# Attention and gated projection: extra steps moved, stores and waits rearranged, idle matmuls dropped, and value products of 512 columns

## The diff under test

Most extra pieces move one or two steps later, and the reciprocals one step earlier. The load of the sums (`DC`) goes ahead of the loads of `ON`. Keys are stored as soon as they are split; queries are stored after the load of the last pair of the running segment has landed. In a step with an extra piece both parts of the value products become one block of 512 columns after the fourth score block. The transposition of the maxima moves to the third score block of its step in pairs 0 and 1. Of the six idle matmuls (`keep_clock`) ahead of pair 0, four go.

```diff
-        for s, kind, n in ((2, "y", 0), (3, "y", 1), (8, "t", 0), (9, "t", 1), (10, "q", 0), (11, "q", 1),
-                           (13, "n", 0), (14, "k", 0), (16, "k", 1), (18, "v", 0), (19, "v", 1),
-                           (21, "r", 0), (24, "r", 1)):
+        for s, kind, n in ((3, "y", 0), (4, "y", 1), (9, "t", 0), (10, "t", 1), (11, "q", 0), (12, "q", 1),
+                           (14, "n", 0), (16, "k", 0), (17, "k", 1), (19, "v", 0), (20, "v", 1),
+                           (22, "r", 0), (26, "r", 1)):
...
-SUMS_STEP, SUMS_AT = 6, [PAIRS, 2 * PAIRS, 3 * PAIRS]
+SUMS_STEP, SUMS_AT = 5, [PAIRS, 2 * PAIRS, 3 * PAIRS]
...
+def turn_at(p, s, j):
+    return s == TURN_STEP and j == (2 if p in FIRST_STEPS else 0) and p + 1 < ALL_PAIRS
...
-            def values(p, s, part):
-                cols = slice(part * VCOLS, (part + 1) * VCOLS)
+            def values(p, s, part, parts=1):
+                cols = slice(part * VCOLS, (part + parts) * VCOLS)
...
-                if part == 1:
+                if part + parts == 2:
                     last.then_inc(pv_done, 1)
...
-                    if s == TURN_STEP and p + 1 < ALL_PAIRS:
-                        turn_maxima(p + 1)
                     rows = [(p + ahead, qt) for ahead, qt in due(p, s) if p + ahead < ALL_PAIRS]
                     for j in range(4):
+                        if turn_at(p, s, j):
+                            turn_maxima(p + 1)
                         scores(p, s, j)
...
-                        if j % 2 == 1:
+                        if extra_at(p, s):
+                            if j == 3:
+                                values_before(p, s, 0, parts=2)
+                        elif j % 2 == 1:
                             values_before(p, s, j // 2)
...
                     maxima(1, qt, hh, kh)
-                keep_clock()
-            for _ in range(3):
-                keep_clock()
+                if qt + 1 < FIRST_AHEAD:
+                    keep_clock()
...
                 nc.gpsimd.tensor_tensor(KB[:, 0, :], KR[:, :], KB[:, 1, :], ALU.subtract).then_inc(k_third, 1)
+                pool.wait_ge(k_third, g + 1)
+                store(g, False)
...
                 pool.wait_ge(q_third, g + 1)
+                before = PAIRS * g - 1
+                pool.wait_ge(ld_st[before % BUFS], 64 * (before // BUFS + 1))
+                store(g, True)
...
                 wait(pool, on_ready, e)
+                heads = slice(H * e, H * (e + 1))
+                pool.dma_start(DC[:, :], os_[heads, :, DH, :].rearrange("h a (k n) -> (h a) k n", n=128))\
+                    .then_inc(dc_loaded, 16)
...
-                pool.dma_start(DC[:, :], os_[heads, :, DH, :].rearrange("h a (k n) -> (h a) k n", n=128))\
-                    .then_inc(dc_loaded, 16)
                 turns(PAIRS * (e + 1) + 1)
...
                 queries2(B + b)
-                store(B + b, True)
-                pool.wait_ge(k_third, B + b + 1)
-                store(B + b, False)
```

More of the change, by code:

```diff
@@ L147, in _number_banks @@
         for s in range(TILES):
-            if s == TURN_STEP and p + 1 < ALL_PAIRS:
-                ST_USE["turn", p + 1] = len(ST_USE)
             for ahead, qt in due(p, s):
@@ L153, in _number_banks @@
             for j in range(4):
+                if turn_at(p, s, j):
+                    ST_USE["turn", p + 1] = len(ST_USE)
                 ST_USE["score", p, s, j] = len(ST_USE)
@@ L537, in values, with values_before @@
                                             stop=(s == TILES - 1 and ends_unit(p)), skip_group_check=True)
-                if part == 1:
+                if part + parts == 2:
                     last.then_inc(pv_done, 1)
-            def values_before(p, s, part):
+            def values_before(p, s, part, parts=1):
                 if s > 0:
-                    values(p, s - 1, part)
+                    values(p, s - 1, part, parts)
                 elif p > 0:
-                    values(p - 1, TILES - 1, part)
+                    values(p - 1, TILES - 1, part, parts)
             def pair(p):
@@ L680, in pair @@
                     step = TILES * p + s
-                    if s == TURN_STEP and p + 1 < ALL_PAIRS:
-                        take_turn(p + 1)
                     for j in range(4):
+                        if turn_at(p, s, j):
+                            take_turn(p + 1)
                         use = ST_USE["score", p, s, j]
```

## The program it belongs to

```python
x = x + attention(layernorm(x), Wq, bq, Wk, bk, Wv, bv, Wo, bo)
n = layernorm(x)
q, k, v = heads(n @ Wq.T + bq), heads(n @ Wk.T + bk), heads(n @ Wv.T + bv)
q = (q / norm(q) + query_embedding) * softplus(temperature)
h = softmax(q @ k.T / sqrt(8)) @ v
gate = ...            # softmax router over h, top 3 of 15, and two shared weights
x = x + (h * gate.sum(-1)) @ Wp.T + bp
```

## Baseline

| what | us |
|---|---|
| median of 3 runs (lowest, highest) | 722.36 (720.71, 723.39) |
| profiled execution, own time | 721.66 |
| its span | 719.9 |
| PE busy | 663.7 (92%) |
| DVE busy | 648.3 (90%) |
| ACT busy | 600.6 (83%) |
| POOL busy | 178.3 (25%) |
| chain that ended last: PE, DVE, DMA | 67%, 19%, 3% |
| value products L535, 4096 instructions, busy | 328.6 |
| idle matmuls L483 ahead of pair 0, on the chain | 3.63 |

### One profiled run, no edit

How to read it: one execution, slowest core, us unless ns; L and a number is a source line. 1 busy time by engine, 2 the same in 40 slices (tenths; PEclk the granted TensorE clock), 3 DMA queues, 4 the chain that set the end, 5 groups by cost and what they waited for, 6 DMA issues and landing times.

```text
span 719.9 us, 16046 instructions
## 1 busy us (share of the span) xinstructions
PE 663.7 (92%) x6500; PEld 191.3 (27%) x6500; DVE 648.3 (90%) x734; ACT 600.6 (83%) x1136; POOL 178.3 (25%) x192
## 2 busy tenths in 40 slices
PE   3589989999999899998999799999999999999993
PEld 1132222222222223322222223332222222222322
DVE  4888999999999887998999787899899999999477
ACT  3455989999999688797999577789899999999890
POOL 4456000000001157880001134894000110000000
PEclk9789999999999999999999899999999999999997
DMA  3515010000002010023102200015101310010021
GB/s 107 185 33 199 24 31 25 30 26 29 28 26 78 20 31 23 17 77 139 32 25 64 56 26 8 24 32 193 38 24 32 89 31 27 28 29 5 7 86 30
DMA packets 22061, 36.20 MB, mean 50 GB/s; under 512 B 5192, under 2 KB 9320, under 8 KB 21988
## 3 DMA queue, kind: packets, MB, share of 16 engines
q1 hardware_dynamic: 18068, 22.14, 10.2%
q0 software_dynamic: 3920, 13.04, 5.3%
HBM read 18.60 MB, written 16.11 MB: 48 GB/s over the span
## 4 chain that ended last, share of the span: by engine, by line
PE 67%; DVE 19%; issue 4%; ACT 4%; DMA 3%; POOL 2%; SPq 1%; DVEq 0%; POOLq 0%; ACTq 0%
PE PV L535 30%; PE ST L520 28%; DVE NM L813 14%; DMA STK<-k_parts 3%; ACT PT L688 3%; PE MX L476 2%; PE ST L591 1%; PE ST L585 1%; ACT E L702 1%; PE MX L591 1%; DVE stats L895 1%; PE ST L501 1%; PE MX L619 1%; PE MX L629 1%; POOL ONN L1178 1%
## 5 line engine op out<-in xcount | busy, mean ns | idle before, releaser
L813 DVE TENSOR_REDUCE NM<-MX 128x1 f32<-128x1024 f32 x512 | 585.5, 1214 | 28.1 <-PE MX L476 26.9
L688 ACT ACTIVATE PT<-ST 128x512 f32<-128x512 f32 x1024 | 555.2, 596 | 59.3 <-PE ST L520 44.1
L535 PE MATMUL PV<-PT,VA 128*32 128x256 f32 x4096 | 328.6, 393 | 5.0 <-ACT E L702 5.0
L476 PE MATMUL MX<-STK,STQ 62*128 62x512 bf16 x1024 | 311.5, 387 | 17.0 <-DVE NM L813 6.6
L520 PE MATMUL ST<-STQ,STK 64*128 64x512 bf16 x1024 | 313.0, 383 | 0.6 <-ACT PT L688 0.3
L535 PEld LDWEIGHTS PV<-PT,VA 128*32 128x32 f32 x4096 | 81.2, 108 | 216.1 <-issue 120.4
L520 PEld LDWEIGHTS ST<-STQ,STK 64*128 64x128 bf16 x1024 | 61.9, 94 | 205.6 <-ACT PT L688 179.7
L1061 POOL TENSOR_SCALAR NB<-TM 16x128 bf16<-16x128 f32 x31 | 8.9, 288 | 353.9 <-ACT TM L709 343.3
L476 PEld LDWEIGHTS MX<-STK,STQ 62*128 62x128 bf16 x1024 | 59.7, 94 | 33.5 <-DVE NM L813 21.5
L1123 POOL TENSOR_TENSOR RN<-N,half_neg 128x32 f32<-128x32 f32 x8 | 43.5, 5435 | 7.0 <-ACT N L725 6.8
L585 PE MATMUL ST<-W,XN 128*128 128x128 f32 x32 | 7.6, 366 | 11.9 <-ACT XN L760 11.0
(11 more groups left out here) (136 smaller groups left out, 285.6 us busy)
## 6 DMA issues: line engine op xcount, KB each, us to landing
STQ<-q_parts SPq DMA_DIRECT2D x62, 96.0 KB
STK<-k_parts SPq DMA_DIRECT2D x62, 96.0 KB
q_parts<-QB POOLq DMA_DIRECT2D x9, 256.0 KB, 2.7
q_parts<-QB POOLq DMA_DIRECT2D x3, 768.0 KB, 5.4
k_parts<-KB POOLq DMA_DIRECT2D x9, 256.0 KB, 5.2
k_parts<-KB POOLq DMA_DIRECT2D x3, 768.0 KB, 9.1
head_sums<-E SPq DMA_DIRECT2D x124, 18.0 KB
STQ<-NB SPq DMA_DIRECT2D x128, 2.0 KB
```

Of the source, the lines that this page charges most:

```text
L476: done = nc.tensor.matmul(MX[:, use % 2, here], STQ[rows, pm % BUFS, qt * 128:(qt + 1) * 128], STK[rows, pm % BUFS, here], start=True, sto ...
L535: last = nc.tensor.matmul(PV[32 * g:32 * g + 32, cols], VA[:, p // PAIRS % 2, v:v + 32], PT[:, s % 2, j, cols], start=(s == 0 and part == ...
L688: nc.scalar.activation(PT[:, s % 2, j, :], st_bank(use), ACT.Exp).then_inc(st_taken, 1)
L813: nc.vector.tensor_reduce(NM[:, pm % 2, c:c + 1], MX[:, use % 2, :], AX.X, ALU.max, negate=True)\
```

## Timing with the edit

Run time went down by 1.5%.

The changed kernel takes 712.86 us (median of 4 runs, 710.13 to 713.20), beside 722.88 us (720.71 to 725.33) for the kernel before on the same chip. The ratio is 0.9852, with a 95% interval of 0.9812 to 0.9893: about 10 us faster. The profiled execution took 712.63 us, its span is 710.8 us.

The account below looks back on a forecast made before the run. DVE's maxima were taken to set the pace outside the boundaries, where DVE's idle time is the cost. Gains of 7, 6, 2.5 and 1.5 us sum to 17, taken as 16: 706 us, between 699 and 715.

Parts of the forecast that it names:

- DVE's idle time is what a boundary costs: Outside the layer boundaries DVE's maxima set the pace, so a boundary costs what DVE stands idle there; no separate size.
- The wait of the output projection for the division: At both boundaries, reciprocals a step earlier and the projection a step later save 2.5 and 4.5 us, 7 in all.
- The load of the last pair's keys beside the stores: At each boundary, keys stored earlier and queries stored after that load save about 3 us, 6 in all.
- The value blocks: In some 26 steps full of pieces, one value block in place of two saves 0.1 us each, 2.5 in all.
- all that comes back: Transposes still wait for the norm and PE stays full there, so the 17 us sum is taken as 16.
- The way to slower: Value block after fourth score starves ACT, delayed query store holds up next segment's first load; about 730 us; slower 0.05.
- The start: Ahead of pair 0 DVE waited 1.98 us for PE; without the four idle matmuls about 1.5 of it goes.

## Looking back

### Why the direction was right and the gain too large

The kernel became 10.0 us faster where 16 were forecast, 712.86 us for a predicted 706 and within the range of 699 to 715. The main cause of the gain is that two waits at the layer boundaries went, for the division ahead of the output projection (put back alone, it costs about 6.8 us) and for a key load held up by stores (3.2 us at the steps that wait for it, with the old order put back alone); the main cause of its being smaller than forecast is that the value block behind the fourth score block made the steps with an extra piece slower, 2.9 us at each boundary, and 3.9 with a rest that was not run by itself.

- **That DVE's idle time is what a boundary costs** held as a sum. Away from the boundaries DVE was busy 71.72 of 72 us (126 to 198 us of the kernel before); over the whole span its busy time stayed (648.3 us before, 647.7 after), and its idle time fell by 8.5 of the 9.1 us that the span lost. Outside a few stretches a step takes the same in both kernels to 0.02 us, so the parts below are told by step times, from the start of one step to the start of another in the profiles.
- **The wait of the output projection for the division, forecast at 7 us, gave 8.7:** 2.6 us at the first boundary and 6.0 at the second. With the division and the projection alone put back the kernel took 720.38 us, about 6.8 more by the ratios. The starting point was read rightly: 11.5 us from reciprocal to result, and a step on each side covers it; the result is now ready at 233.45 us for a projection at 237.01. Part of the second boundary's gain is the clock, as the forecast had seen: in the kernel before the same steps took 17.89 us there for 14.49 at the first boundary, the result came 12.3 us behind the reciprocal, and the granted clock was at half from 408.5 to 415.3 us. By an estimate from these numbers (3.4 us less the 0.8 of the longer wait) 2.6 of the 6.0 us are the clock's.
- **The load of the last pair's keys beside the stores, forecast at 6 us, gave 5.95,** which is luck in part. With the stores' old order put back alone the kernel took 713.69 us, and by step times 0.96 us came back at the first boundary and 2.22 at the second, 3.2 in all. At the first boundary the kernel before had lost 1.7 us more than at the second, with half the clock from 333.4 to 336.8 us right behind the wait. Why the old order cost only 0.96 us there when put back is open.
- **The value blocks, forecast to save 2.5 us, cost instead: this is the step that failed.** It counted 0.1 us for a start and a wait saved by each 512-column block, a figure that no row gave, and not what the first half had been doing at its old place: it ran while the third score block waited for its bank, which ACT still held. Behind the fourth it stands in front of the piece, and in a step with a query projection ACT waits 1.06 us for the piece, for 0.71 before. The stretch with eleven of the pieces (step 6 of pair 9 to step 4 of pair 12, and the same at the second boundary) rose from 63.38 to 67.28 us. With only the two halves put back it took 64.37 us and the kernel 705.78; with two halves behind the fourth score block it stayed at 67.33 and 711.36 us; with one block of 512 columns behind the second score block it took 64.27 and 703.69 us. So the place costs 2.9 to 3.0 us at each boundary and the width nothing: two halves side by side took 1.07 us, one block 1.06. The Trainium skill ("TensorE: Matmul & The Clock Gate", section "Wait — 56ns, not 53.3ns?") gives a fixed cost of about 2.5 ns per matmul beyond its columns; a saving of a tenth of a microsecond per block would not come out of that, and the trace agrees. The remaining 1.0 us at each boundary is put down to the later positions of the pieces by difference only; 0.46 of it went when the division and the output projection were put back. For all that comes back the forecast had set aside 1 us; it was 8.3, with the 0.50 us that the last steps lost.
- **The way to slower had named it.** That a block behind the fourth score block starves ACT was given as the strongest way to a slower kernel, for 5 us or more net loss at each boundary. The mechanism was there, at about 0.26 us a piece (2.9 us over eleven), and too small for the sign; the other half of that way, a query store that holds up the next segment's first load, did not happen: from step 6 of pair 13 to pair 16, in which that load is first used, it took 40.92 us, for 41.23 before.
- **The start, forecast at 1.5 us for the four idle matmuls left out, gave 2.4, for another reason.** 0.47 us of it was there before anything changed. Without the idle matmuls the first exponential came 3.7 us sooner behind the first of the maxima, but from there to the last step of pair 1 it took 39.09 us, for 35.19 with the idle matmuls put back alone; that kernel took 711.98 us, no more than without them. Of the 3.9 us 2.2 are the half-clock stretch from 59.4 to 66.2 us: the profile of the kernel with the stores put back, whose start is the same, lacks that stretch and has 36.85. So leaving them out gave about 2.1 us where the clock stayed up, and nothing where it fell. The gain that is left, 2.06 us (37.25 to 35.19), lies at the transposition of the maxima, moved to the third score block: from step 4 to step 5 pairs 0 and 1 took 3.63 us each before, and 2.21 and 2.24 after. That move had not been priced at all, and it was not run by itself.

While the key load was late, with POOL's stores and SP's load in flight together, the DMA share stood at 0.95 to 1.04. The Trainium skill ("DMA: Bandwidth & Descriptors", section "Issuing engines are not separate DMA queues") says that transfers started by different engines run on the same 16 DMA engines and interleave, and the trace agrees.

### What to carry to other kernels

Work that looks movable on a full engine may be filling a wait: before two blocks are joined and moved, look at what the engine would do in the old place, and price the move by the wait that opens there, not by the starts saved. A result that travels through several engines and HBM is cheaply covered by starting it a step earlier and using it a step later, and a change of several parts is judged by step times, in which a gain of 17 us and a loss of 8 show side by side.

### What the runs showed of the hardware

Whether PE's granted clock falls to its lower level (1.2 of 2.4 GHz) behind short waits of PE varies from run to run of the same kernel. The three runs of the changed kernel with a mean clock of 0.979 took 712.63 to 713.20 us, the one with 0.985 took 710.13. The three kernels that differ from it in the value blocks alone show the same two groups, 2.4 to 2.8 us apart by their means. The profile of the changed kernel, of the first kind, has half clock from 59.4 to 66.2 us, behind three waits of PE for DVE's maxima, of 0.20, 0.43 and 0.31 us:

```profile
54.21 0.60 PE L481 MATMUL MX<-STK,STQ 62*128 62x512 bf16 x2 [0.20 <-DVE NM L820]
...
57.72 0.39 PE L481 MATMUL MX<-STK,STQ 62*128 62x512 bf16 x1 [0.43 <-DVE NM L820]
...
58.85 0.39 PE L481 MATMUL MX<-STK,STQ 62*128 62x512 bf16 x1 [0.31 <-DVE NM L820]
```

In the profile of the run with the stores put back, of the second kind (0.985), the same three waits have the same lengths, but the stretch is missing, and from the first exponential to the last step of pair 1 it takes 36.85 us in place of 39.09. With the idle matmuls kept, no run was below 0.983, and the four lay within 0.93 us.
